# Gated cross attention with a two-layer local transformer: one-term key transposes, a reordered output chain, a shift by matmul and a contraction in pieces

**Profile.** The page is one execution under the profiler, slowest core; times in us unless marked ns, Lnnn a source line. Parts: engine busy times, 40 slices in busy tenths (PEclk is TensorE's granted clock), DMA queues, the critical chain, the costliest instruction groups (busy, mean ns, idle before and its releaser), DMA issues.

```text
span 293.1 us, 5622 instructions; the slowest of 8 cores (289.0 to 293.1 us)
## 1 busy us (share of the span) xinstructions
PE 258.3 (88%) x1928; PEld 222.7 (76%) x1928; DVE 213.0 (73%) x617; ACT 163.6 (56%) x395; POOL 129.2 (44%) x134
## 2 busy tenths in 40 slices
PE   0798999779899999899977998989999989977996
PEld 0576799567587888688976988867888868967985
DVE  0468886979978788995739547678797998675561
ACT  1225862155788787857443543668797967631430
POOL 1022296435858585791051026293949484012000
PEclk9997999979999999999959999999999999997999
DMA  6999860000000000150110000530000000000101
GB/s 55 235 326 316 283 157 2 0 0 2 3 0 11 0 11 1 30 197 11 21 62 1 0 2 0 168 121 0 11 1 11 2 9 12 2 11 0 36 0 56
DMA packets 9763, 15.89 MB, mean 54 GB/s; under 512 B 1454, under 2 KB 7483, under 8 KB 9736
## 3 DMA queue, kind: packets, MB, share of 16 engines
q1 hardware_dynamic: 9592, 15.40, 18.5%
q0 software_dynamic: 144, 0.13, 0.6%
HBM read 14.35 MB, written 0.66 MB: 51 GB/s over the span
## 4 chain that ended last, share of the span: by engine, by line
PE 59%; DVE 17%; ACT 9%; issue 6%; DMA 3%; SPq 2%; POOL 2%; DVEq 0%; ACTq 0%; POOLq 0%
PE ps L1021 10%; PE ps L1168 8%; PE ps L1096 6%; PE ps L1041 6%; PE ps L1178 6%; PE ps L1079 5%; PE ps L1114 4%; PE ps L1067 4%; DVE ps L1627 3%; DMA xq<-x_seq 3%; ACT probs L733 2%; PE ps L950 2%; ACT hidh L813 2%; PE ps L974 2%; PE ps L1105 2%
## 5 line engine op out<-in xcount | busy, mean ns | idle before, releaser
L528 POOL TENSOR_TENSOR rn<-ssum,minus_half 128x8 f32<-128x8 f32 x21 | 34.5, 1641 | 56.8 <-DVE ssum L1460 56.6
L1021 PE MATMUL ps<-attn_hi_sb,xT 128*128 128x512 f32 x128 | 44.9, 406 | 0.7 <-DVE xT L1441 0.7
L733 ACT ACTIVATE probs<-probs,minus_max 128x256 f32<-128x256 f32 x80 | 39.7, 498 | 8.5 <-DVE minus_max L1522 8.5
L1522 DVE CUSTOM_DVE_ANT_0 probs<-ps,mask_sb,rn 128x256 f32<-128x256 f32 x80 | 33.8, 479 | 2.0 <-PE ps L1067 2.0
L1168 PE MATMUL ps<-hnTh,w_hi 128*114 128x256 f32 (+3 forms) x96 | 30.4, 317 | 4.2 <-DVE hnTl L1619 3.1
L1168 PE MATMUL ps<-hnTh,w_lo 128*114 128x256 f32 (+3 forms) x96 | 29.6, 309 | 0.0
L1168 PE MATMUL ps<-hnTl,w_hi 128*114 128x256 f32 (+3 forms) x96 | 29.6, 308 | 0.0
L1021 PEld LDWEIGHTS ps<-attn_hi_sb,xT 128*128 128x128 f32 x128 | 24.1, 188 | 6.9 <-issue 0.7
L1021 PE MATMUL ps<-attn_lo_sb,xT 128*128 128x512 f32 x64 | 25.2, 394 | 0.0
L1079 PE MATMUL ps<-ident,probs 128*128 128x128 f32 x160 | 23.3, 277 | 1.7 <-ACT probs L733 0.3
L1041 PE MATMUL ps<-ident,rot 128*128 128x128 f32 x132 | 20.0, 294 | 4.8 <-ACT sq L711 3.8
(11 more groups left out here) (166 smaller groups left out, 685.4 us busy)
## 6 DMA issues: line engine op xcount, KB each, us to landing
attn_w<-wqkv SPq DMA_DIRECT2D x2, 1536.0 KB, 10.8
w_flat<-w SPq DMA_DIRECT2D x2, 1364.0 KB
tab<-tables SPq DMA_DIRECT2D x2, 768.0 KB, 14.0
w_in<-w SPq DMA_DIRECT2D x2, 570.0 KB
xq<-x_seq SPq DMA_DIRECT2D x8, 128.0 KB, 7.2
attn_w<-wo SPq DMA_DIRECT2D x2, 512.0 KB, 9.9
rows<-rows SPq DMA_DIRECT2D x1, 769.0 KB, 9.3
state<-x_own SPq DMA_DIRECT2D x1, 768.0 KB, 16.2
```

The source lines that it names most:

```text
L528: pool.tensor_tensor(rn[:, t % 2, c], ssum[:, n % 2, c], minus_half[:, 0:H], ALU.pow).then_inc(inverted, 1)
L733: act.activation(probs[:, a, i, :], probs[:, a, i, :], ACT.Exp, scale=-1.0, bias=minus_max[:, t % 2, h:h + 1], accum_out=lsum[:, t % 2, h: ...
L1021: mm = pe.matmul(bank[:, :], xT[:, a, c, at:at + P], wqkv_s[b][:, c, i * INNER:(i + 1) * INNER], start=(c == n == 0), stop=(c == DC - 1 an ...
L1522: dve.tensor_tensor_reduce(out=probs[:, a, i, :], in0=score_of(a, i), in1=mask, scale=rn[:, t % 2, H + h:H + h + 1], scalar=-MASKED, op0=A ...
```

**Old kernel.**

| what | value |
|---|---|
| time, median of three runs | 295.41 us |
| the profiled execution's own time | 294.9 us |
| its span on the slowest core | 293.1 us (the eight cores: 289.0 to 293.1 us) |
| busy: TensorE, VectorE, ScalarE, POOL | 258.3 us (88%), 213.0 us (73%), 163.6 us (56%), 129.2 us (44%) |
| chain that ended last | PE 59%, DVE 17%, ACT 9%, issue 6%, DMA 3% |
| PE waits for the low hidden half before `contract` (L1178 <- DVE hidl L1636) | 4.0 us in 4 waits |
| PE waits for the low normalised half before `expand` (L1168 <- DVE hnTl L1619) | 3.1 us in 2 waits |
| PE clock granted, 40 slices | 0.9 or more in nearly all; 0.5 in the slice from about 146.5 to 153.9 us |

**Reference program.**

```python
def shift_token(t):                       # second half of the features comes from the token before
    t1, t2 = jnp.split(t, 2, axis=-1)
    t2 = jnp.pad(t2, ((0, 0), (1, 0), (0, 0)))[:, :-1]
    return jnp.concatenate([t1, t2], axis=-1)

def rotary_xpos(q, k):
    ...
    q = q * cos * scale + rotate_half(q) * sin * scale
    k = k * cos / scale + rotate_half(k) * sin / scale
    return (q, k)

def _layer(x, wqkv, qs, ksc, wo, lg, lb, w1, b1, w2, b2):     # x: (2, 2048, 256)-like, 8 heads of 64
    h = shift_token(x)
    q, k, v = jnp.split(h @ wqkv, 3, axis=-1)
    ...
    q, k = l2norm(q) * qs, l2norm(k) * ksc
    q, k = rotary_xpos(q, k)
    o = local_attention(q, k, v)          # windows of 128, each looks at itself and the one before
    x = x + o @ wo
    h = shift_token(x)
    mu = h.mean(-1, keepdims=True)
    var = h.var(-1, keepdims=True)
    h = (h - mu) / jnp.sqrt(var + 1e-05) * lg + lb
    a, g = jnp.split(h @ w1 + b1, 2, axis=-1)
    return x + (a * jax.nn.gelu(g, approximate=False)) @ w2 + b2

x = x + jnp.tanh(g_xattn[0]) * cross_attention(layernorm(x), ctx_1024, ...)
x = x + jnp.tanh(g_ffn[0]) * two_layers(x)        # _layer twice; x: (4, 1024, 256)
```

**Change tried.** It does five things. POOL adds the keys' two rotated terms after it has made them, for all tiles whose queries were already added so, and `transpose_k` then takes one term. In an attention step the output's chain (inverse of the sums, its spread by TensorE, the copy and the normalising of the output) goes ahead of the next keys' transposes, rounding and split, with its spread in another PSUM bank; TensorE no longer waits for the split queries there. The last tile's shifted half is made by two products on TensorE (with an identity matrix moved by one column, and with the last column of the identity for the first row) into PSUM, instead of by three DMAs. The contraction of the first group is done in two halves of the pieces, for both tiles, with the transposes of the second group's normalised rows between them, and VectorE's order around it is changed to fit. The splits of the next layer's attention weights on VectorE go behind the first two gates of the second group.

```diff
@@ buffers and banks
-        shifted = sb("shifted", [P, T, P])
+        shifted = sb("shifted", [P, T - 1, P])
+        shift_w = sb("shift_w", [P, P])
...
+        def shifted_of(t):
+            return shifted[:, t, :] if t + 1 < T else ps[4][:, D:D + P]
+
         def linv_bank(t):
-            return ps[4] if t + 1 < T else ps[3]
+            return ps[2] if t + 1 < T else ps[3]
@@ SyncE
+            sp.dma_start(shift_w[:, 1:P], ident_in[:, 0:P - 1]).then_inc(d_shift_w, 16)
...
-                for t in range(1, T):
+                for t in range(1, T - 1):
                     load_shifted(l, t)
...
+                    sp.wait_ge(x_attn, q_before(l, T - 1) + 1)
                     load_output_weights(l + 1)
@@ POOL, rotate_keys
-                ins.then_inc(k_prod, 1)
+                ins.then_inc(k_terms, 1)
+                pool.wait_ge(k_terms, n - 1)
+                pool.tensor_tensor(rot[:, 1, 0, :], rot[:, 1, 0, :], rot[:, 1, 1, :], ALU.add).then_inc(k_prod, 1)
@@ ScalarE, step
                 round_q(l, t + 1)
+                copy_o(l, t)
                 round_k(l, t + 1)
-                copy_o(l, t)
                 round_o(l, t)
@@ TensorE, transpose_rotated
-                terms = 1 if i == 0 and added(l, t) else 2
+                terms = 1 if added(l, t) else 2
@@ TensorE, step
                 weigh(l, t, 1)
+                spread_linv(l, t)
                 transpose_k(l, t + 1)
-                pe.wait_ge(q_hi, q_before(l, t + 1) + 1)
-                pe.wait_ge(q_lo, q_before(l, t + 1) + 1)
-                spread_linv(l, t)
                 if t + 2 < T:
                     project_k(l, t + 2)
@@ TensorE, new functions
+            def shift_last(l):
+
+                t = T - 1
+                pe.wait_ge(d_shift_w, 16)
+                pe.wait_ge(ones_set, 2)
+                pe.wait_ge(x_attn, q_before(l, t) + 1)
+                pe.matmul(shifted_of(t), shift_w[:, :], state[:, t, P:D], start=True, stop=True)
+                mm = pe.matmul(shifted_of(t)[0:1, :], ident[:, P - 1:P], state[:, t - 1, P:D], start=True, stop=True)
+                mm.then_inc(shifted_last, 1)
+
+            def contract_pieces(l, g, tiles, pieces):
+
+                for m in pieces:
+                    pe.wait_ge(hid_lo, (l * NG + g) * NM + m + 1)
+                    for j in tiles:
+                        for k, (a, b) in enumerate(HALF_SPLIT):
+                            mm = pe.matmul(output_bank(GROUPS[g][j]), (hidh, hidl)[a][0:MW[m], m, j * P:(j + 1) * P],
+                                           w2_s[b][0:MW[m], m, :], start=(m == k == 0), stop=(m == NM - 1 and k == 2))
+                        if m == NM - 1:
+                            mm.then_inc(contracted, 1)
+
             def contract(l, g, j):
...
+                contract_pieces(l, g, (j,), range(NM))
@@ TensorE, feed-forward part
                 expand(l, 0, 4)
+                shift_last(l)
                 expand(l, 0, 5)
                 pe.wait_ge(w2_split, (l + 1) * NM)
-                contract(l, 0, 0)
-                contract(l, 0, 1)
-                pe.wait_ge(x_attn, q_before(l, t) + 1)
+                pe.wait_ge(hid_lo, l * NG * NM + NM // 2)
+                contract_pieces(l, 0, (0, 1), range(NM // 2))
                 transpose_hn(l, 1)
+                contract_pieces(l, 0, (0, 1), range(NM // 2, NM))
@@ VectorE, step
                 rotate_queries(l, t + 1)
+                invert_sums(l, t)
                 if t > 1:
                     add_to_state(l, t - 1)
                 if t == T - 2:
                     tile_stats(l, 0, (0, 1))
                     group_var(l, 0)
-                invert_sums(l, t)
                 sum_q(l, t + 1)
...
                 split_q(l, t + 1)
+                normalise_o(l, t)
                 split_k(l, t + 1)
-                normalise_o(l, t)
@@ VectorE, feed-forward part
                 copy_pT(l, t, 1)
+                tile_stats(l, 1, (0, 1))
                 normalise_o(l, t)
                 gate(l, 0, 0)
                 split_oT(l, t)
                 split_hid(l, 0, 0)
-                for m in (1, 2):
-                    gate(l, 0, m)
-                    split_hid(l, 0, m)
+                gate(l, 0, 1)
+                split_hid(l, 0, 1)
                 add_to_state(l, t)
-                tile_stats(l, 1, (0, 1))
-                for m in (3, 4):
-                    gate(l, 0, m)
-                    split_hid(l, 0, m)
+                gate(l, 0, 2)
+                split_hid(l, 0, 2)
                 tile_stats(l, 1, (2,))
                 group_var(l, 1)
+                gate(l, 0, 3)
+                split_hid(l, 0, 3)
+                group_apply(l, 1)
+                gate(l, 0, 4)
+                split_hid(l, 0, 4)
                 gate(l, 0, 5)
+                scale_hnT(l, 1)
                 split_hid(l, 0, 5)
-                group_apply(l, 1)
-                scale_hnT(l, 1)
                 split_hnT(l, 1)
...
-                if not last:
-                    split_attn(l + 1, 0)
-                    split_attn(l + 1, 1)
-
                 for m in range(NM):
                     gate(l, 1, m)
                     split_hid(l, 1, m)
...
                     if not last:
+                        if m < 2:
+                            split_attn(l + 1, m)
```

More of the change, by code:

```diff
@@ L244, in program @@
         d_tab1 = sem("d_tab1")
-        d_shifted = [sem(f"d_shifted{t}") for t in range(T)]
+        d_shift_w, shifted_last = sems("d_shift_w shifted_last")
+        d_shifted = [sem(f"d_shifted{t}") for t in range(T - 1)]
         consts_set, vp_ones, column_zeroed, tanh_done, folded, tab_ready = sems(
@@ L258, in program @@
                           ("std_inverted", ("lnq", "lnf")), ("normed", ("lnq",))))
-        beta_added, xT_ps, xT_ready, queries_ps, xqT_ps, relu_ready, qprime_ready, attended, dense_b_set = sems(
-            "beta_added xT_ps xT_ready queries_ps xqT_ps relu_ready qprime_ready attended dense_b_set")
+        beta_added, xT_ps, xT_ready, queries_ps, xqT_ps, relu_ready, qprime_ready, attended = sems(
+            "beta_added xT_ps xT_ready queries_ps xqT_ps relu_ready qprime_ready attended")
         z_sums_ready, z_ready, att_ready, attT_ps, attT_ready, dense_done, y_centred, x1_ready, x_ready = sems(
@@ L270, in program @@
             "q_prod khat_ready k_prod qT_ps kT_ps q_hi q_lo k_hi k_lo")
-        q_terms, first_k_terms = sems("q_terms first_k_terms")
+        q_terms, k_terms, first_k_terms = sems("q_terms k_terms first_k_terms")
         mask_ready, scored, maxed, exped, pT_ps, pTA_ready, pTB_ready, pv_done = sems(
@@ L576, in add_b2 @@
                     pool.wait_ge(hn_ready, q_before(l, t) + 1)
-                    if t + 1 < T:
+                    if t + 2 < T:
                         pool.wait_ge(d_shifted[t + 1], (l + 1) * 48)
@@ L1170, in expand @@
                     mm.then_inc(expanded, 1)
-            def contract(l, g, j):
[L1174 to L1180, removed]
+            def shift_last(l):
[15 more added lines that the diff above has]
+                            mm.then_inc(contracted, 1)
+            def contract(l, g, j):
+                contract_pieces(l, g, (j,), range(NM))
             keep_clock(15)
@@ L1264, in _ @@
             dve.memset(ones[:, :], 1.0).then_inc(ones_set, 1)
+            dve.memset(shift_w[:, 0:1], 0.0).then_inc(ones_set, 1)
             dve.memset(vp[:, :, P:KVC], 1.0).then_inc(vp_ones, 1)
@@ L1554, in tile_stats @@
                     dve.bn_stats(fst[:, j, 0, :], state[:, t, 0:P]).then_inc(ffn_stats, 1)
-                    dve.wait_ge(d_shifted[t], (l + 1) * 48)
-                    dve.bn_stats(fst[:, j, 1, :], shifted[:, t, :]).then_inc(ffn_stats, 1)
+                    dve.wait_ge(*((d_shifted[t], (l + 1) * 48) if t + 1 < T else (shifted_last, l + 1)))
+                    dve.bn_stats(fst[:, j, 1, :], shifted_of(t)).then_inc(ffn_stats, 1)
             def group_var(l, g):
@@ L1572, in group_apply @@
                                       ALU.subtract, ALU.mult)
-                    dve.tensor_scalar(hn[:, j, P:D], shifted[:, t, :], fmv[:, j, 0:1], frs[:, j:j + 1],
+                    dve.tensor_scalar(hn[:, j, P:D], shifted_of(t), fmv[:, j, 0:1], frs[:, j:j + 1],
                                       ALU.subtract, ALU.mult).then_inc(hn_ready, 1)
```

**Estimate beforehand.** TensorE, busy for 88% of the span, was taken to bound the kernel. Terms: 4.5 - 1.3 + 2 + 1 + 3 = 9.2 us, a little less for two shift products: 286.8 us, between 282.5 and 291.5.

**Effect.** The kernel now needs 0.94% less time.

The changed kernel takes 292.66 us (median of seven runs) against 295.41 us before; the ratio is 0.9906, with a 95% interval from 0.9879 to 0.9934. It is faster, but by 2.8 us and not by the 8.6 us forecast, and the time lies above the range. Now and then some cores show a lower granted clock for a whole run, which takes several microseconds longer; such runs are left out of the ratios and of the times of the experiments, and for the last two kernels no ratio to before is given, since all but one of the seven runs of the kernel before were of that kind there.

What follows compares the result with a forecast made beforehand.

Steps and rivals of the forecast that it cites:

- The transposes: Attention steps, nine key tiles: TensorE transposes one term, four transposes fewer, 0.5 us off each tile, 4.5 us in all.
- the output's chain moved forward: Attention steps: the earlier output chain lets the row maxima start sooner, 1 us in all.
- POOL's addition: Keys' rotated terms in attention steps: priced at 1.29 us, still fits before the transposes, except at the second layer's entry.
- The last attention step of each layer: Ahead of the spread, TensorE's 1.19 us wait for the split queries is dropped: 2 us for both layers.
- The entry to the second layer: First key tile of layer 2: POOL's addition doesn't fit, 1.3 us added and 0.5 us saved.
- The feed-forward part: Both layers: half the contraction fills TensorE's idle gap, attention-weight splits move later, less later hidden parts: 3 us net.
- the shift products: Two new TensorE products for the last tile's shifted half: take a little off the 9.2 us sum.
- the roundings of the weights: Feed-forward part: ScalarE's rounding of weights now stands before that of the normalised halves; a counterweight within 3 us net.
- the way to a slower kernel: POOL's longer chain and later last hidden parts stall TensorE, clock stays lower through the contraction: 297 us; slower 0.04.

Runs made afterwards that it cites:

- the last two kernels: Against the changed kernel: no POOL addition for any tile, 290.35 us; two terms for second layer's first and both last tiles' keys, later weight roundings, 285.45 us.

**Why the prediction was wrong.**

**The outcome and its main cause.** Forecast were 8.6 us less, measured 2.8 (292.66 us against 295.41). The change saves 3.1 us in the six middle attention steps and 6.0 us around the first group's contraction in the two layers. It loses or forgoes most of that in three places, where something it put on POOL, or ScalarE's rounding of weights, stands ahead of what TensorE needs next, and TensorE, having waited, runs at the lower of its two clock levels for a while. With those three places undone in one kernel (two terms for the keys of the last tile and for the first keys of the second layer, weight roundings later) the time was 285.5 us against 292.7. So the three cost about 7 us, and the stretches of the traces give the same sum: 2.2 us in the last steps, 2.9 around the roundings, 2.0 at the entry.

**The transposes: right for six of nine tiles.** The forecast took 0.5 us a tile from four transposes fewer, 4.5 us for nine tiles, and 1 us in all for the output's chain moved forward. The kernel with no addition on POOL had middle steps of 14.0 us and the changed one 13.6: 0.44 us. That is 2.6 us for the six tiles of the middle steps; the chain moved forward gave 0.5 there. POOL's addition, forecast at 1.29 us and to fit in those steps, took 1.28 and did fit. For the other three tiles, the last of each layer and the first of the second, the addition cost more than the transposes saved. With no addition at all the kernel took 290.4 us, 2.3 less than the changed one.

**The last attention step of each layer: wrong, and the largest miss.** The forecast took 2 us for both layers from dropping the 1.19 us in which TensorE waited for the split queries ahead of the spread of the sums' inverses, and 1 us more from the transposes. Measured from the fourth tile's scores to the first expansion, the first layer took 18.0 us by the median against 17.9 before, and the second 19.4 against 17.9: 1.6 us lost where 3 were forecast as a gain. The wait wasn't TensorE's own. VectorE was busy for 13.2 of the 14.4 us of that step before, as it also normalises the first feed-forward group there, and its last operation, the split of the keys, ended 0.5 us ahead of the scores that need it, so that at most 0.5 of the 1.19 us was to be had. Dropping a wait ahead of the spread only moved it: TensorE now waits 0.62 us for the normalised rows and 1.34 for the split of the keys, which has the output's normalising (0.6 us) ahead of it on VectorE. The step of the forecast that failed is that it priced a wait without following who stands behind the next one. Even with two terms for the last tile's keys, so without POOL's addition, each layer's stretch took 17.6 us against 17.9: 0.6 us for both and not 2. POOL's addition made it worse. The small VectorE operation for the first group's variance runs beside it and takes 0.51 us in place of 0.17, until the addition is over, and the normalised rows come that much later; the forecast looked only at whether the addition was done before the transposes. With two terms for the last tile's keys the step was 0.35 us shorter and the stretch behind it ran at the full clock on all cores, 3.2 us against 4.6. With the addition kept and the old order of the step restored, the time stayed within the spread of the runs (292.0 us).

**The entry to the second layer: right in kind, too small.** The forecast added 1.3 us for the addition and took 0.5 off for the transposes, 0.8 us in all. The entry took 2.2 us more. TensorE waited 1.9 us for the addition, where it had waited 0.6 for POOL's products, which is the 1.3 us, and on three cores, whose clock stayed up, the entry took 12.7 us against 12.0 before, which is the forecast's 0.8 us. On the other five it ran at the lower clock behind that wait and the entry took 14.2: the missing 1.5 us are the clock. With two terms there it took 11.8 us on all cores at a clock of 1.00.

**The feed-forward part: right in its sum, by terms that the forecast didn't size one by one.** Forecast were 3 us net, a little less for the shift products; measured were 2.8. The contraction stretches gave 2.4 and 3.6 us. Some 2.3 of these 6.0 us are the clock, of which the forecast said nothing on the side of the gain: before, a contraction stretch took 9.3 us on a core with a full clock and 10.7 to 11.8 on the others, and the 21 products that the forecast counted at 4.85 us stood 0.21 us apart there, where they stand 0.12 apart at the full clock. The rest is waits and the gap that the second half of the pieces now fills; no run parts these. The first group's expansions went from 14.7 to 15.4 us, with the two shift products in them, which take 0.6 us in the trace. The second group's expansions in the first layer cost 1.8. The forecast named the roundings of the weights as a counterweight and gave them no price. Moved behind the first hidden pieces, they gave back 2.0 us in the contraction and 0.9 in the expansions, 2.9 in all. So that the sum came out is partly luck: a gain by the clock and a cost of the roundings, of like size and both without a price, made up for each other.

**The clock.** The forecast spoke of the lower clock only as the way to a slower kernel, and gave it no term in the likely case. In the changed kernel it fell behind a wait in each of the three places: on the slowest core the granted clock was 0.63 in the stretch behind the last step, 0.90 in the second group's expansions and 0.88 in the entry, where a product took 0.41 us in place of 0.28 and stood 0.21 us from the next in place of 0.12. The Trainium skill's page "TensorE: Matmul & The Clock Gate" says in its Part 1 that the array has two clocks, 1.2 and 2.4 GHz, set by how busy it has been, and that the moment of the change differs from run to run. The traces agree, and show it from core to core too: behind the same last step of the first layer the stretch took 3.2 us on five cores and 4.6 on three, with the same waits ahead.

**What to carry to other kernels.**

Before a wait is booked as a gain, find the next thing its engine needs and who delivers that: in the last step VectorE, busy for 92% of the step before, stood behind both. When work is moved to an idle engine, look at everything that queues there behind it, and beside it, and not only at the result of the moved work; the same addition let TensorE save 0.44 us in a middle step, and cost about 2 us at the entry, where TensorE's next instructions were the transposes that need it (a third tile's contraction stood behind them in its order; putting that ahead wasn't tried), and 2.2 us in the two last steps, where it held a small operation of VectorE. A wait of TensorE of one or two microseconds can cost nearly as much again at the lower clock (1.5 us behind waits of 0.6 and 1.3). So sparing a few tiles can be worth more than the rest of a change: the three tiles here were worth 4.2 us, the addition on the other six 2.6.

**What the runs showed of the hardware.**

A small VectorE operation can be held by a POOL operation that it doesn't depend on. Two lines of the changed kernel, in a middle step:

```profile
106.56 1.28 POOL L559 TENSOR_TENSOR rot<-rot 128x512 f32<-128x512 f32 x1
...
106.85 1.01 DVE L1484 TENSOR_SCALAR ssum<-ssum 128x8 f32<-128x8 f32 x1
```

The 128x8 operation takes 0.17 us elsewhere in the same trace. Here it took 1.01 us and ended at 107.86, 0.02 us behind POOL's addition. Not every operation of POOL does this: beside its 128x8 operation L535 one of the same form took 0.17 us. The 128x2 addition for the variance took 0.51 us beside POOL's addition in the last step, on all cores, and 0.17 in the kernel that leaves out that addition; there the whole step was 0.35 us shorter. In the kernel with the old order of the last step, it took 0.92 us and ended at 120.54, again 0.02 us behind the addition (120.52). The Trainium skill's "GPSIMD Engine Reference" says in its section Specifications that POOL shares its SBUF interfaces with VectorE, with contention for some forms of VectorE's instructions. The trace agrees that the two can hold each other up, though it doesn't show which form does, and it adds a price: an operation of 0.17 us can last until POOL's is over.
